# Moving weight rests, diagonals and squares between engines and blocks in a four-stage perceiver layer

## Chip, cores and metric

The kernel runs on all 8 cores of one Trainium2 chip, each core on its own 4 of 32 sequences and with a full copy of the weights. The metric is device time in microseconds of the slowest core.

## What is computed

Three residual layers on a latent x of 32 x 64 x 256, all in float32:

```
x = x + xattn(layernorm(x), ctx)     # 16 query heads, 4 kv heads of 128, keys = 128 context + 64 own, rope, q and k rms-normed
x = x + scan(layernorm(x))           # x_dbl = x @ x_proj.T -> dt_low, B, C;  dt = softplus(dt_low @ dt_w + b)
                                     # h = exp(dt*A) * h + dt*B*x ;  y = h . C + D*x    (256 channels, 16 states)
x = x + ffn(layernorm(x))            # h = h + attn(rmsnorm(h)) (16 heads, causal); then rmsnorm, router, 16 experts top 6, shared expert
```

## The kernel before

A core holds 256 tokens as two tiles of 128 (NT = 2) with 256 features (KD = 2 halves). The work is four blocks in a row: `cross_attention`, `selective_scan`, `self_attention`, `mixture_of_experts`. Each block gives every engine its own instruction list, written out by hand; engines meet by semaphores, and at a block's end all engines meet in a barrier, so nothing of the next block starts before the last engine has ended its list.

**Weights.** 53 pieces (`PIECES`) come through a ring of 12 slots (`SLOTS`). To keep float32 accuracy with the faster matmul format each piece becomes two parts: ScalarE rounds it to `w_high` (`round`, L110), and VectorE or GpSimd makes the rest `w_low = raw - high` (`rest`, L115). `product` (L126) then makes three matmuls where one would do. `XA_SPLITS[s]` says which pieces step s of cross-attention handles: the first list is rounded by ScalarE before its PT copy and rested by VectorE, the second is rounded at the end of the step and rested by GpSimd.

**Cross-attention** has 8 steps (`XA_ORDER`, a kv group and a tile each). In `run(s)` TensorE makes the queries of step s+2 (`project_q`), turns the probabilities (`p_turn`, L837), makes context keys and values (`project_context`), turns queries and keys of s+1, multiplies by values (`values`, L847), makes own keys and values (`project_kv`), the scores of s+1 (`scores`, L828) and the output product with OT. The helpers go round it:

- VectorE: `inverse` (rinv, L586), the ropes of the queries (L552 to L555), **its weight rest**, the PT[1] copy (L619), the context product (L567), the KT copy (L582), the low part of OT (L629), ropes and VS copies of `project_kv`, and `maxima(s + 1)` (L591).
- ScalarE: two `exps` (L457), `normalise(s, 1)` (L463), first list of roundings, PT[0] copy (L482), squares for the norms, QT copy (L449), OT high (L494), second list of roundings.
- GpSimd: `normalise(s, 0)`, which makes PR (L719), `norms(s + 2)` (L699 to L712), then **its weight rests**.

Steps 6 and 7 project nothing new; tile 0's inputs of the scan (`first`, a `ScanInputs`) are made among them. After step 4 VectorE makes two skip products (`skip_diagonals`, L601). The block ends with `positive`, `step_sizes` (dt and u) and the residual of tile 1 on VectorE (L595).

**Scan.** 16 batches of 4 states of one half of one tile, 8 batches a tile. For batch q TensorE makes BX as UT times B on diagonals (`make_input`, L1080) and spreads C (`spread_c`); ScalarE makes four decays exp(A dt) (L994) into a ring of 5; VectorE runs the scan (L1037, `tensor_tensor_scan`) and multiplies with C (`read_out`, L1024); GpSimd adds pairs of states (cs, L1063); TensorE sums into Y (`add_up`). `on_diagonal` is the identity with B in the place of ones: ScalarE makes four of them (L981) for every second batch, since both halves use the same. Between the batches all engines prepare tile 1's inputs (`second`): VectorE `moments` and `normalise`, GpSimd `deviation`, TensorE `turn`, `project`, `expand`, ScalarE `keep`, `low_rank`, `magnitude`, VectorE `split`, `positive`, GpSimd `step_sizes`, TensorE `turn_u`, ScalarE `keep_u`. For tile 0 `turn_u` and `keep_u` stand at the head of this block.

**Self-attention** ends with VectorE adding ACC to X2 for both tiles once `wo_done` has reached the last head. **The experts' block** begins with ScalarE's squares of X2 (L1461), Ln and Exp (rr), VectorE's xn (L1504), TensorE's turns into banks G[1] and U[1], ScalarE's HT high (L1470) and VectorE's XF (L1507) and HT low, each half after ScalarE's; then the router product and `route`, whose steps are chained by `link`, and the 25 units of gate, up and down products. `keep_warm` issues matmuls whose result nobody reads.

Of the kernel before, what the change touches and what calls it, by code (L numbers as in the profile page):

```python
# [22 lines left out]
P = 128  # L23
# [19 lines left out]
HEADS = 16  # L43
# [107 lines left out]
class ScanInputs:  # L151
# [8 lines left out]
    def __init__(self, nc, ctx, X, t, tables):  # L160
# [6 lines left out]
        self.BT = k.sb("BT", [P, DSTATE])  # L167
# [124 lines left out]
XA_SPLITS = [([4], [5]), ([6, 7], [8]), ([9], [10]), ([11], [12]), ([13], [14]), ([15], [16]), ([17], [18]), ([], [])]  # L292
# [3 lines left out]
POOL_RESTS = {1} | {j for _, by_pool in XA_SPLITS for j in by_pool} | set(SA_SPLITS.values())  # L296


def cross_attention(nc, X, xd, d, w, tables, first):
# [6 lines left out]
    with ExitStack() as ctx:  # L306
# [95 lines left out]
        def _(act):  # L402
# [67 lines left out]
            def run(s):  # L470
# [29 lines left out]
                for j in XA_SPLITS[s][1]:  # L500
                    w.round(act, j)

# [19 lines left out]
            act.activation(tables["A"][:], tables["alog"][:], ACT.Exp).then_inc(tables["a_exp"], 1)  # L522

        @block.vector
        def _(dve):
# [78 lines left out]
            def run(s):  # L604
# [8 lines left out]
                for j in XA_SPLITS[s][0]:  # L613
                    w.rest(dve, j)
# [64 lines left out]
        def _(pool):  # L679
# [46 lines left out]
            for s in range(XA_STEPS):  # L726
# [4 lines left out]
                if s == TILE0_LAST + 1:  # L731
                    first.deviation(pool)
                if s + 2 < XA_STEPS:
                    norms(s + 2)
                for j in XA_SPLITS[s][1]:
                    w.rest(pool, j)

        @block.tensor
        def _(pe):
# [188 lines left out]
def selective_scan(nc, X, w, tables, first):  # L928
# [7 lines left out]
    WIDE = 4  # L936
# [4 lines left out]
    ON_POOL = Q - 2  # L941
    with ExitStack() as ctx:
# [7 lines left out]
        UT, on_diagonal = [sb(f"UT{t}", [P, KD, P]) for t in range(NT)], [sb(f"on_diagonal{t}", [P, DSTATE, P]) for t in range(NT)]  # L950
# [7 lines left out]
        consts, b_diagonal, cb_full, decay_full, bx_full, state_full, cy_full, cs_full, y_full, cs_dve = (  # L958
            sem(n) for n in ("consts", "b_diagonal", "cb_full", "decay_full", "bx_full", "state_full", "cy_full", "cs_full", "y_full", "cs_dve"))
# [16 lines left out]
        def _(act):  # L976
            def diagonals(q):
                t, _, states = batch(q)
                act.wait_ge(inputs[t].bc_first, 1)
                for n in states:  # L980
                    last = act.activation(on_diagonal[t][:, n, :], ident[:], ACT.Copy, scale=inputs[t].BT[:, n:n + 1])  # L981
                last.then_inc(b_diagonal, 1)

            diagonals(0)
            first.keep_u(act, M[0], UT[0])
            act.wait_ge(consts, 1)
            for q in range(Q):
# [9 lines left out]
                if q % KD == 0 and q + KD < Q and (q + KD) % PER_TILE:  # L997
                    diagonals(q + KD)
                if q == 0:
                    second.keep(act, M[0])  # L1000
                if q == 2:
                    second.low_rank(act, M[1])
                if q == 4:
# [3 lines left out]
                if q == 6:  # L1007
                    diagonals(PER_TILE)
                    second.keep_u(act, M[1], UT[1])

        @block.vector
        def _(dve):
            for buf in decay:
                dve.memset(buf[:, :, :, 0:1], 0.0)
            dve.wait_ge(tables["a_exp"], 1)
            dve.tensor_scalar(A[:], A[:], -1.0, None, ALU.mult).then_inc(consts, 1)
# [14 lines left out]
            second.normalise(dve)  # L1031
            for q in range(Q):
# [20 lines left out]
        def _(pool):  # L1053
            second.constants(pool)
            second.deviation(pool)

            for q in range(ON_POOL):
# [5 lines left out]
                pool.tensor_tensor(cs[q % RING][:], cy[q % RING][:, 0:2, :], cy[q % RING][:, 2:4, :], ALU.add).then_inc(cs_full, 1)  # L1063

# [688 lines left out]
```

## Time and profile before

| | us |
|---|---|
| median of 3 runs | 301.88 (301.78 to 302.11) |
| profiled execution, its own time | 301.73 |
| its span on the slowest core | 299.7 |
| spans of the 8 cores | 296.7 to 299.7 |
| mean granted clock of the cores | 0.983 to 0.994 |
| busy, TensorE / VectorE / ScalarE / GpSimd | 261.1 / 182.2 / 187.8 / 145.0 |

The span runs from the first to the last instruction of the slowest core; the execution's own time is 2.0 us longer. Busy times are sums over the whole span. The four blocks lie at about 0 to 117.5, 117.8 to 157.1, 157.3 to 233.1 and 233.4 to 297. A granted clock of 1.00 is TensorE's 2.4 GHz.

### The profile page before, as it was taken

To read this page: it belongs to the slowest core of one execution; us is meant where nothing else is said; L and a number is where in the kernel's file an instruction comes from. 1 tells how busy PE (TensorE), PEld (TensorE's weight loads), DVE (VectorE), ACT (ScalarE), POOL (GpSimd) and SP (SyncE) were. 2 spreads that over 40 slices of the span, in tenths; PEclk is the share of its full clock that TensorE was granted. 3 is DMA by queue.
4 is the path that set the end of the run, shared out by engine and by line. 5 is a ranking of instruction groups with operands and counts; after the bars stand their busy time and mean duration, and the time that the engine had idled before them with its cause. 6 is when DMAs were issued, how large, how long until landed. Compare 5 with 4: busy or idle time off the path is not lost. (4 is left out here: it accounts for less than half of the span.)

```text
span 299.7 us, 5536 instructions; the slowest of 8 cores (296.7 to 299.7 us)
## 1 busy us (share of the span) xinstructions
PE 261.1 (87%) x1902; PEld 234.3 (78%) x1902; DVE 182.2 (61%) x417; ACT 187.8 (63%) x595; POOL 145.0 (48%) x152
## 2 busy tenths in 40 slices
PE   5587988889879696888967999999998799999994
PEld 4476967879769585454547899999997689999993
DVE  3677876666697526688984444434443446776762
ACT  3467997787778475798912466555544476566631
POOL 3387595585674441134410376776556034344342
PEclk9869999999999799999999999999999999999999
DMA  5997962620272021100000203432334415563001
GB/s 143 318 328 259 153 173 72 191 76 0 70 209 73 0 71 37 36 2 0 0 0 3 70 2 79 120 81 93 105 107 137 129 54 163 167 190 116 2 1 35
DMA packets 9883, 28.96 MB, mean 97 GB/s; under 512 B 1184, under 2 KB 2592, under 8 KB 9632
## 3 DMA queue, kind: packets, MB, share of 16 engines
q1 hardware_dynamic: 9024, 26.16, 28.5%
q0 software_dynamic: 688, 2.39, 4.0%
q8 instruction: 15, 0.25, 0.3%
q14 instruction: 12, 0.10, 0.1%
q10 hardware_dynamic: 144, 0.07, 0.1%
HBM read 29.13 MB, written 0.26 MB: 98 GB/s over the span
## 5 line engine op out<-in xcount | busy, mean ns | idle before, releaser
L115 POOL TENSOR_TENSOR w_low<-w_raw,w_high 128x1024 fp32r<-128x1024 f32 (+1 forms) x23 | 51.4, 2234 | 14.7 <-ACT w_high L110 13.6
L110 ACT ACTIVATE w_high<-w_raw 128x1024 fp32r<-128x1024 f32 (+1 forms) x53 | 50.1, 947 | 5.4 <-DMA w_raw<-w_attn_dram 5.4
L1581 POOL TENSOR_TENSOR me_HH<-me_hw,me_HH 128x256 fp32r<-128x256 f32 x25 | 22.2, 888 | 38.1 <-ACT me_HH L1487 38.0
L115 DVE TENSOR_TENSOR w_low<-w_raw,w_high 128x768 fp32r<-128x768 f32 (+1 forms) x30 | 34.1, 1138 | 4.3 <-ACT w_high L110 4.2
L126 PE MATMUL sa_J<-sa_HT,w_high 128*128 128x256 f32 x128 | 24.7, 291 | 0.9 <-DVE sa_HT L1285 0.9
L1319 POOL TENSOR_TENSOR sa_PR<-sa_PR,sa_rinv 128x256 f32<-128x256 f32 x16 | 9.8, 613 | 30.2 <-DVE sa_rinv L1262 30.2
L1037 DVE TENSOR_TENSOR_SCAN ss_state<-ss_decay,ss_BX 128x512 f32<-128x512 f32 x16 | 19.4, 1215 | 5.0 <-ACT ss_decay L994 4.5
L126 PE MATMUL me_ACC<-w_high,me_HH 128*128 128x256 f32 x100 | 22.2, 285 | 0.2
L1487 ACT ACTIVATE me_HH<-me_hw 128x256 fp32r<-128x256 f32 x25 | 10.5, 418 | 18.1 <-DVE me_hw L1552 17.7
L126 PE MATMUL xa_J<-w_high,xa_XT 128*128 128x256 f32 (+1 forms) x60 | 19.6, 379 | 1.5 <-DVE xa_XT L544 0.9
L1063 POOL TENSOR_TENSOR ss_cs<-ss_cy 128x256 f32<-128x256 f32 x14 | 10.2, 725 | 21.9 <-DVE ss_cy L1024 21.8
L126 PEld LDWEIGHTS sa_J<-sa_HT,w_high 128*128 128x128 f32 x128 | 19.5, 189 | 1.1 <-DVE sa_HT L1285 1.1
L1209 ACT ACTIVATE sa_PR<-sa_S,sa_nmax 128x128 f32<-128x128 f32 x32 | 11.5, 363 | 14.1 <-DVE sa_nmax L1257 14.1
L994 ACT ACTIVATE ss_decay<-si_dt,A 128x126 f32<-128x126 f32 x64 | 19.3, 385 | 0.0
L126 PE MATMUL me_G<-me_HT,w_high 128*128 128x256 f32 x100 | 18.8, 281 | 0.4 <-ACT me_sg L1481 0.4
L126 PE MATMUL me_U<-me_HT,w_high 128*128 128x256 f32 x100 | 18.7, 279 | 0.0
L837 PE MATMUL xa_T<-ident,xa_PR 128*128 128x128 f32 x64 | 9.7, 279 | 9.7 <-POOL xa_PR L719 9.7
L1552 DVE TENSOR_TENSOR me_hw<-me_C,me_hu 128x256 f32<-128x256 f32 x22 | 9.3, 425 | 14.4 <-PE me_C L1610 14.3
L126 PE MATMUL sa_J<-sa_HT,w_low 128*128 128x256 f32 x64 | 17.9, 280 | 0.0
L126 PEld LDWEIGHTS me_ACC<-w_high,me_HH 128*128 128x128 f32 x100 | 16.9, 188 | 1.0 <-POOL me_HH L1581 0.5
L704 POOL TENSOR_TENSOR xa_t<-xa_t 128x512 f32<-128x512 f32 x8 | 16.2, 2019 | 3.1 <-DVE xa_t L555 3.0
L699 POOL TENSOR_TENSOR xa_qn<-xa_t,xa_rs 128x512 f32<-128x512 f32 (+1 forms) x16 | 15.2, 948 | 4.9 <-ACT xa_rs L429 3.3
(256 smaller groups left out, 852.4 us busy)
## 6 DMA issues: line engine op xcount, KB each, us to landing
w_raw<-w_attn_dram SPq DMA_DIRECT2D x28, 512.0 KB, 6.0
w_raw<-w_moe_dram SPq DMA_DIRECT2D x25, 384.0 KB, 3.8
sel_e<-sel_e_dram POOLq DMA_DIRECT2D x1, 1408.0 KB, 7.8
sel_bc<-sel_bc_dram POOLq DMA_DIRECT2D x1, 768.0 KB, 10.3
xa_ctx_raw<-ctxT_dram SPq DMA_DIRECT2D x2, 256.0 KB, 9.1
plain<-plain_dram SPq DMA_DIRECT2D x1, 324.0 KB, 17.1
X<-x_dram SPq DMA_DIRECT2D x2, 128.0 KB, 6.4
xa_tab<-rope_norm_dram SPq DMA_DIRECT2D x1, 256.0 KB, 7.8
```

Source lines behind the costliest of these rows:

```text
L110: act.activation(self.part(HI, j), self.raw(j), ACT.Copy).then_inc(self.rounded, 1)
L115: engine.tensor_tensor(self.part(LO, j), self.raw(j), self.part(HI, j), ALU.subtract).then_inc(self.ready(j)[0], 1)
L126: last = pe.matmul(out, lhs(a), rhs(b), start=start and (a, b) == THREE[0], stop=stop and (a, b) == THREE[-1], **kw)
L699: return pool.tensor_tensor(qn[s % 2][:, heads, :], t1[s % 2][:, heads, :], rs[s % 2][:, heads, None].broadcast_to([P, heads.stop - heads. ...
L704: pool.tensor_tensor(t1[s % 2][:, 0:4, :], t1[s % 2][:, 0:4, :], t2[s % 2][:, 0:4, :], ALU.add).then_inc(t_sum, 1)
L994: last = act.activation(decay[q % DECAY_RING][:, m, :, 1:], inputs[t].dt[:, half, :].rearrange("p (b l) -> p b l", l=LEN)[:, :, 1:], ACT.E ...
L1037: dve.tensor_tensor_scan(state[q % RING][:].rearrange("p m t -> p (m t)"), decay[q % DECAY_RING][:].rearrange("p m b l -> p (m b l)"), BX[ ...
L1063: pool.tensor_tensor(cs[q % RING][:], cy[q % RING][:, 0:2, :], cy[q % RING][:, 2:4, :], ALU.add).then_inc(cs_full, 1)
L1209: last = act.activation(PR[h % 2][:, t, :], S[h % 2][:, t * P:(t + 1) * P], ACT.Exp, bias=nmax[h % 2][:, t:t + 1], accum_out=rsum[h % 2][: ...
L1319: pool.tensor_tensor(PR[h % 2][:], PR[h % 2][:], rinv[h % 2][:, :, None].broadcast_to([P, NT, P]), ALU.mult).then_inc(pr_full, 1)
L1487: act.activation(HH[i % 2][:, HI], hw[i % 2][:], ACT.Copy).then_inc(hh_hi, 1)
L1581: pool.tensor_tensor(HH[i % 2][:, LO], hw[i % 2][:], HH[i % 2][:, HI], ALU.subtract).then_inc(hh_full, 1)
```

## The change

- Cross-attention: ScalarE rounds pieces 4, 5, then 6 in step 0, and 7, then 8 in step 1 (before: 4, then 5; 6 and 7, then 8). VectorE's rests (one a step: 4, 7, 9, 11, 13, 15, 17) stand after the KT copy, ahead of OT's low part. GpSimd's rests stand right after PR and ahead of `norms`, one step later than before: none in step 0, 5 and 6 in step 1, then 8, 10, 12, 14, 16, 18.
- Exp of A moves from the end of that block's ScalarE list to the end of step 6; GpSimd negates A and makes the first diagonals in that block. `turn_u` and `keep_u` of tile 0 move into it too.
- Scan: GpSimd makes all diagonals, four in one instruction, at the head for batches 2 and 4 and then after the sums of batches 0, 2, 4, 6 and 8 for batches 6, 8, 10, 12 and 14. `keep`, `low_rank`, `magnitude` and `keep_u` of tile 1 stand after decays 2, 3, 5 and 7 (before: 0, 2, 4, 6); `normalise` after the first scan; `expand` at batch 3 (before: 2).
- Experts: squares, Ln and Exp stand at the end of self-attention's block; the addition of tile 0 waits for its own sum only. XF is made second half first, crosswise to ScalarE's HT. `scale(0)` stands inside `route`. 12 `keep_warm` matmuls become 9 (5 of them at the end of self-attention's block).

```diff
+    def diagonals(self, pool, out, states, full):
+        pool.tensor_tensor(out, self.tables["ident"][:][:, None, :].broadcast_to([P, len(states), P]),
+                           self.BT[:, states[0]:states[0] + len(states), None].broadcast_to([P, len(states), P]), ALU.mult).then_inc(full, 1)
...
-XA_SPLITS = [([4], [5]), ([6, 7], [8]), ([9], [10]), ([11], [12]), ([13], [14]), ([15], [16]), ([17], [18]), ([], [])]
+XA_SPLITS = [([4, 5], [6]), ([7], [8]), ([9], [10]), ([11], [12]), ([13], [14]), ([15], [16]), ([17], [18]), ([], [])]
+XA_DVE_RESTS = [[4], [7], [9], [11], [13], [15], [17], []]
+XA_POOL_RESTS = [[], [5, 6], [8], [10], [12], [14], [16], [18]]
...
@@ cross_attention, scalar @@
+                if s == TILE0_LAST + 1:
+                    act.wait_ge(tables["plain_in"], 16 * PLAIN_TABLES)
+                    act.activation(tables["A"][:], tables["alog"][:], ACT.Exp).then_inc(tables["a_exp"], 1)
...
-            act.activation(tables["A"][:], tables["alog"][:], ACT.Exp).then_inc(tables["a_exp"], 1)
+            first.keep_u(act, scan_banks[0])
@@ cross_attention, vector, run(s) @@
-                for j in XA_SPLITS[s][0]:
-                    w.rest(dve, j)
                 bank, n = t_use["p", s, 1]
...
                     k_copy(s + 1)
+                for j in XA_DVE_RESTS[s]:
+                    w.rest(dve, j)
                 dve.wait_ge(ot_hi, s + 1)
@@ cross_attention, gpsimd @@
                     first.deviation(pool)
+                for j in XA_POOL_RESTS[s]:
+                    w.rest(pool, j)
                 if s + 2 < XA_STEPS:
                     norms(s + 2)
-                for j in XA_SPLITS[s][1]:
-                    w.rest(pool, j)
+            pool.tensor_scalar(tables["A"][:], tables["A"][:], -1.0, None, ALU.mult).then_inc(tables["a_exp"], 1)
+            first.diagonals(pool, tables["first_diagonal"][:], list(range(WIDE)), tables["b_diagonal"])
@@ cross_attention, tensor @@
+            pe.wait_ge(first.rz_full, 1)
+            first.turn_u(pe, scan_banks[0])
@@ selective_scan @@
+    DIAGONALS_BEHIND = {0: 6, 2: 8, 4: 10, 6: 12, 8: 14}
...
             second.constants(pool)
+            diagonals(KD)
             second.deviation(pool)
+            diagonals(2 * KD)
             for q in range(ON_POOL):
...
+                if q in DIAGONALS_BEHIND:
+                    diagonals(DIAGONALS_BEHIND[q])
@@ self_attention @@
+            for t in range(NT):
+                act.wait_ge(x2_full, t + 1)
+                last = act.activation(sqs[:, t, :], X2[:, t, :], ACT.Square, scale=DIM ** -0.5, accum_out=msq[:, t:t + 1])
...
-            dve.wait_ge(wo_done, HEADS)
-            for t in range(NT):
-                dve.tensor_tensor(X2[:, t, :], ACC[t][:, 0:DIM], X2[:, t, :], ALU.add)
+            for t, done in enumerate(((acc_first, 1), (wo_done, HEADS))):
+                dve.wait_ge(*done)
+                dve.tensor_tensor(X2[:, t, :], ACC[t][:, 0:DIM], X2[:, t, :], ALU.add).then_inc(x2_full, 1)
@@ mixture_of_experts @@
+            for c, (bank, full) in reversed(list(enumerate(turned))):
+                dve.wait_ge(full, 1)
+                if c == 0:
+                    dve.wait_ge(ht_hi, 1)
+                dve.tensor_scalar(XF[:, c, :], bank[:, 0:TOKENS], ln2[:, c:c + 1], None, ALU.mult).then_inc(xf_full, 1)
```

## Rows read from the trace of the kernel before

**Rows 1.** Stretches between maxima in cross-attention: length, each engine's busy us, clock, DMA.
```profile
36.80:49.10 12.30, 10.53 (x74) 9.39 (x73) 9.30 (x20) 10.16 (x36) 8.30 (x8) 1.00 0.46 121
...
60.60:72.20 11.60, 10.34 (x74) 9.47 (x73) 7.26 (x18) 9.34 (x35) 7.80 (x7) 1.00 0.16 48
...
83.70:95.70 12.00, 10.28 (x74) 9.41 (x73) 10.09 (x19) 9.16 (x35) 6.78 (x7) 1.00 0.46 132
95.70:107.20 11.50, 8.56 (x50) 7.51 (x49) 5.66 (x15) 6.26 (x17) 4.67 (x6) 0.85 0.10 36
```
**Rows 2.** TensorE's waits from 27 to 117.8: total us, times, longest.
```profile
PE xa_T L837 <- POOL xa_PR L719: 9.7, 7, 2.6
```
**Rows 3.** Timeline of GpSimd in cross-attention: start us, us, instruction, idle before it.
```profile
61.57 2.40 POOL L115 TENSOR_TENSOR w_low<-w_raw,w_high 128x1024 fp32r<-128x1024 f32 x1
63.93 0.82 POOL L719 TENSOR_TENSOR xa_PR<-xa_PR,xa_rinv 128x384 f32<-128x384 f32 x1
65.02 2.29 POOL L704 TENSOR_TENSOR xa_t<-xa_t 128x512 f32<-128x512 f32 x1 [0.27 <-DVE xa_t L555]
67.78 1.04 POOL L699 TENSOR_TENSOR xa_qn<-xa_t,xa_rs 128x512 f32<-128x512 f32 x1 [0.47 <-ACT xa_rs L429]
...
84.65 2.40 POOL L115 TENSOR_TENSOR w_low<-w_raw,w_high 128x1024 fp32r<-128x1024 f32 x1
```
**Rows 4.** Timeline of VectorE in cross-attention.
```profile
60.63 1.02 DVE L591 TENSOR_REDUCE xa_nmax<-xa_S 128x2 f32<-128x384 f32 x2
...
64.95 1.22 DVE L115 TENSOR_TENSOR w_low<-w_raw,w_high 128x1024 fp32r<-128x1024 f32 x1
...
68.52 0.42 DVE L567 TENSOR_TENSOR xa_t<-xa_J,xa_tab 128x256 f32<-128x256 f32 x1 [0.46 <-ACT xa_VC L437]
...
70.50 0.69 DVE L629 TENSOR_TENSOR xa_OT<-xa_PO,xa_OT 128x512 fp32r<-128x512 f32 x1 [0.94 <-ACT xa_OT L494]
...
72.18 1.02 DVE L591 TENSOR_REDUCE xa_nmax<-xa_S 128x2 f32<-128x384 f32 x2
...
84.65 2.68 DVE L601 TENSOR_SCALAR diag<-ident,plain 128x128 f32<-128x128 f32 x2
```
**Rows 5.** Timeline of ScalarE in the step from 60.6.
```profile
63.17 0.80 ACT L463 ACTIVATE xa_PR<-xa_PR,xa_rinv 128x192 f32<-128x192 f32 x2 [0.23 <-DVE xa_rinv L586]
63.88 1.04 ACT L110 ACTIVATE w_high<-w_raw 128x1024 fp32r<-128x1024 f32 x1
65.51 0.60 ACT L482 ACTIVATE xa_PT<-xa_T 128x512 f32<-128x512 f32 x1 [0.58 <-PE xa_T L837]
```
**Rows 6.** The scan's state tile: ns min/median/max, first and last start; idle before it.
```profile
L1037 DVE TENSOR_TENSOR_SCAN ss_state<-ss_decay,ss_BX x16: 1208/1216/1221, 120.6 to 152.3; 128x512 f32<-128x512 f32 x16
L1024 DVE TENSOR_TENSOR ss_cy<-ss_CB,ss_state x16: 664/666/684, 124.3 to 154.4; 128x512 f32<-128x512 f32 x16
...
  ACT ss_decay L994: 4.5, 3
```
**Rows 7.** Groups of instructions in the scan block: count, busy us, mean ns, idle before.
```profile
L1063 POOL TENSOR_TENSOR ss_cs<-ss_cy 128x256 f32<-128x256 f32 x14 | 10.2, 725 | 21.9 <-DVE ss_cy L1024 21.8
```
**Rows 8.** Timeline at the border from cross-attention to the scan.
```profile
117.07 0.42 DVE L595 TENSOR_TENSOR X<-xa_ACC,X 128x256 f32<-128x256 f32 x1
...
117.78 1.28 ACT L981 ACTIVATE ss_on_diagonal<-ident,si_BT 128x128 f32<-128x128 f32 x4 [2.37 <-PEq L306]
...
119.22 1.26 ACT L994 ACTIVATE ss_decay<-si_dt,A 128x126 f32<-128x126 f32 x4
```
**Rows 9.** Timeline of ScalarE and VectorE, then a wait of TensorE, at the experts' head.
```profile
233.41 0.42 ACT L1461 ACTIVATE me_sqs<-X 128x256 f32<-128x256 f32 x1 [2.10 <-PEq L1136]
...
234.97 0.62 DVE L1504 TENSOR_SCALAR me_xn<-X,me_rr 128x256 f32<-128x256 f32 x2 [1.84 <-ACT me_rr L1467]
...
236.52 0.48 DVE L1507 TENSOR_SCALAR me_XF<-me_G,plain 128x256 f32<-128x256 f32 x1 [0.93 <-ACT me_HT L1470]
...
PE me_G L126 <- ACT me_sg L1481: 0.4, 1, 0.4
```

More of the change, by code:

```diff
@@ L928, in selective_scan @@
 def selective_scan(nc, X, w, tables, first):
-    WIDE = 4
     PER_HALF = DSTATE // WIDE
@@ L976, in _ @@
         def _(act):
[L977 to L986, printed above, removed]
+            act.wait_ge(tables["a_exp"], 2)
             for q in range(Q):
@@ L1006, in _ @@
                     second.logarithm(act)
-                if q == 6:
-                    diagonals(PER_TILE)
-                    second.keep_u(act, M[1], UT[1])
+                if q == 7:
+                    second.keep_u(act, M[1])
         @block.vector
@@ L1040, in _ @@
                     read_out(q - 1)
+                else:
+                    second.normalise(dve)
                 if q == 3:
@@ L1053, in _, with diagonals @@
         def _(pool):
+            def diagonals(q):
+                t, _, states = batch(q)
+                pool.wait_ge(inputs[t].bc_first, 1)
+                inputs[t].diagonals(pool, on_diagonal[q // KD][:], states, b_diagonal)
             second.constants(pool)
+            diagonals(KD)
             second.deviation(pool)
+            diagonals(2 * KD)
             for q in range(ON_POOL):
@@ L1074, in make_input @@
             def make_input(q):
-                t, half, states = batch(q)
+                t, half, _ = batch(q)
                 pe.wait_ge(b_diagonal, q // KD + 1)
@@ L1079, in make_input @@
                     pe.wait_ge(state_full, q - BB_RING + 1)
[L1080 removed]
+                pe.matmul(BX[q % BB_RING][:, :], inputs[t].UT[:, half, :], on_diagonal[q // KD][:], start=True, stop=True).then_inc(bx_full, 1)
             def spread_c(q):
@@ L1101, in _ @@
             pe.wait_ge(tables["diag_full"], 1)
-            first.turn_u(pe, M[0])
-            for q in range(2):
-                spread_c(q)
             pe.wait_ge(first.xf_full, 2)
@@ L1107, in _ @@
                 make_input(q)
-            second.turn(pe, M[0])
+            for q in range(2):
+                spread_c(q)
             skip(0)
@@ L1118, in _ @@
                     add_up(q - 2)
+                if q == 0:
+                    second.turn(pe, M[0])
                 if q == 1:
                     second.project(pe, M[1])
-                if q == 2:
+                if q == 3:
                     second.expand(pe, M[0])
@@ L1555, in _ @@
             route()
-            for i in range(FREE_UNITS):
+            for i in range(1, FREE_UNITS):
                 scale(i)
```

75 lines of the change are left out of this document (40 added, 35 removed).

## The prediction, made before the change was run

> **What bounds the kernel now.** I read four things in this order: the stretches between one start of the score maxima and the next in cross-attention, TensorE's waits there, the timelines of the three helper engines over one such step, then the scan's state instruction and the two block borders.
>
> In cross-attention a step lasts 11.5 us where nothing special falls in it and 12.0 to 12.3 in two of them; TensorE works 10.3 us of each [rows 1]. Its bubble is one wait of about 1.4 us a step (9.7 us, 7 times, the longest 2.6) for GpSimd's normalised probabilities PR [rows 2]. They are late because GpSimd is still in a weight rest: that starts at 61.57 and lasts 2.40, and PR follows at 63.93 [rows 3], though ScalarE, whose half of the normalising needs a rinv that VectorE makes later, began at 63.17 [rows 5]. In step 6, from 95.7 on, the granted clock was 0.85, so part of the stretch ran at the 1.2 GHz level, around that longest bubble [rows 1, 2].
>
> In the scan VectorE is the engine to watch. It starts 16 scans from 120.6 to 152.3, 2.11 us apart; one batch costs it only about 1.72 (scan 1.22 and product 0.67, each overlapping the next by some 0.08), and it sat waiting 4.5 us in 3 places for ScalarE's decays [rows 6]. ScalarE makes four decays in 1.26 us, and every second batch also four diagonals in 1.28 [rows 8].
>
> **The change, part by part.**
>
> *Cross-attention steps.* Let M be the start of the maxima, 60.63. I go round the loop that remains when GpSimd's rest no longer stands ahead of PR. M to ScalarE's own normalise (63.17, behind its exps) 2.54, to the weight rounding 0.71, and from there to the earliest PT copy 0.95 (the rounding's 1.04 less overlap) [rows 4, 5]. From the PT copy (65.51) to VectorE's context product (68.52) 3.01, because that waits for ScalarE's squares. Product and KT copy end at 69.56 (0.94 of idle before 70.50), so the next instruction could start at 69.48: 0.96. **Here the new code puts VectorE's rest**, 1.22 less overlap, 1.14, where VectorE used to sit idle for 0.94. Then low OT to the next maxima, 72.18 − 70.50 = 1.68 [rows 4]. Sum 2.54+0.71+0.95+3.01+0.96+1.14+1.68 = **10.99 us** against 11.55. TensorE alone would need about 10.2 (11.55 less its bubble), so it now waits 0.8, and the loop of ScalarE and VectorE sets the step. PR is ready by M + 2.54 + 0.82, and TensorE's turn of it (0.7 to the copy) by M + 4.1, just ahead of the PT copy at M + 4.2. What is late next is the PT copy, and behind it all that ScalarE has queued.
>
> Step by step, against the old stretches. Step 0 had no GpSimd rest in its way; it gets a second rounding ahead of the PT copy (+0.95) and the rest in the loop (+0.8): **+1.7**. Step 1: GpSimd rests pieces 5 and 6 (2 × 2.35) and goes straight on to the rope sum, which VectorE's rest then meets. What that costs, a row shows: two skip products of VectorE, SBUF to SBUF, started together with a GpSimd rest of 2.40 and took 2.68 instead of some 0.4 [rows 3, 4]; they waited the rest out. I take +0.9 on 10.99, against 12.3: **−0.4**. Steps 2 to 4: 3 × −0.56 = **−1.7**. Step 5: 12.0 before, now without that collision: **−1.0**. Step 6: the bubble falls from 2.6 to about the 1.3 that left the clock at 1.00 in the step from 60.6, −1.3; the 8.56 us of TensorE work at clock 0.85 then run at full clock, −1.2; but GpSimd's rest of piece 16 now starts right after the deviation, and VectorE's normalise waits it out, +0.5: **−2.0**. Step 7: PR no longer sits behind piece 18, −0.3. Border: the residual ended at 117.49 and ScalarE began at 117.78, so a border costs 0.29 [rows 8]; now the turn of u and keep_u (some 0.4 each) come ahead of it and end 0.55 behind the residual. The two make **+0.25**. Together **−3.1 us** at the start of the scan block.
>
> The Trainium skill (SBUF — State Buffer, "Who interferes with whom") calls such a collision an exclusive lock of a port pair that VectorE and GpSimd share, held for the whole instruction by whichever issues first. The trace agrees (2.68 us beside 2.40). If the two shared the bandwidth instead, the +0.9 and the +0.5 would go and the whole sum below would be 1.4 larger.
>
> *Scan block.* ScalarE loses 32 diagonals, 8 × 1.28 = 10.2 us. Counting from the border: TensorE can start make_input at 0.2 and the scan follows it by 1.23, so the first scan stands at 1.4; before, 120.6 − 117.8 = 2.8, behind diagonals and UT. Then 15 batches at 1.72 = 25.8, since ScalarE needs only 1.21 a batch and has five decay buffers. On top, VectorE's side jobs for tile 1: split 0.9 and positive 0.6. The normalise takes the place of the product that batch 0 hasn't; GpSimd issues diagonals(4) right after the deviation (2.0 to 3.05), and VectorE, free at 2.6, waits to 3.15; the second scan is at 3.1 all the same. One stall stays: positive sits at batch 4, but magnitude now follows decay 5 on ScalarE and expand comes at batch 3 on TensorE; I get its input at 11.8 and VectorE free at 11.05, 0.75. Last scan at 1.4 + 25.8 + 1.5 + 0.75 = 29.5, against 152.3 − 117.8 = 34.5 [rows 6, 8]: **−5.0 us**.
>
> GpSimd's new instruction, 128x512 with both inputs spread, isn't in the trace. Below: not under the 1.04 of the product of the same size with one spread input; above: the 2.29 of the sum of that size, waiting included [rows 3]. I take 1.04, whose form is nearest. With two sums of 0.73 [rows 7] GpSimd then has 2.5 of 3.4 us in a pair of batches, so it hides. At 2.29 it has 3.75: five pairs lose 0.32 each and the head 2 × 1.25, 4.1 in all.
> The Trainium skill (GPSIMD Engine Reference, "Elementwise — side-by-side cycle accounting") has about 2.6 cycles an element for tensor_tensor at 1.2 GHz; as an estimate from that page 512 elements are 1.1 us, and the sum would stay as it is.
>
> *Experts' border.* Before, squares began at 233.41, after the border, and xn at 234.97, 1.56 after the first square and so 1.15 after the second (0.42 each, back to back). Now the square of tile 0 runs while VectorE adds tile 1; the adds ended 0.28 ahead of the old first square, so the second starts at about 233.1, Exp is done at 234.2, and a border of 0.29 follows: xn at 234.5, −0.45. XF is made in the bank that ScalarE isn't in, so one of its two steps of 0.48 less overlap no longer stands behind HT, −0.4. scale(0) between the links lets gates(2) go, which waited 0.4 for sg and then for hu: −0.2 [rows 9]. **−1.1**. The keep_warm matmuls dropped lay in waits. The rest of the route comes 0.5 later; its reader, the transpose of cw, stands behind 1.4 us of gates(2).
>
> **Sum.** −3.1 − 5.0 − 1.1 = −9.2 us against the profiled execution's 301.73 us (span 299.7 and 2.0 outside it): 292.5. The median is 0.15 above that execution, so **292.7 us**.
>
> **Rivals.**
> - *TensorE's floor is reached.* VectorE's rest finds room after all (OT arrives later than I think): five steps at 10.2, another −4.0, 288.7. For it: the 0.94 of idle there. Against: the loop's sum. 12%.
> - *Cross-attention gains nothing*: the rest ahead of low OT and the collisions cost what GpSimd's order gives, 295.8. For it: a margin of only 0.56 a step. 18%.
> - *Tile 1's inputs are late.* Each stands one batch later in the new order; if ScalarE waits for project and expand as it does now, VectorE loses 3 of its old 4.5 us again: 295.7. 14%.
> - *GpSimd becomes the scan's bound*, and the kernel is slower. Diagonals of D us cost 5 × (D − 1.97) + 2 × (D − 1.04); that eats the 9.2 us from D = 3.0 on, and at D = 3.5 it is 12.6 us, 305.3. For it: both inputs are spread. Against: 1.04 and 2.29 are the nearest rows. 5%, of which 2% close to D = 3.0.
> - My forecast, 290.5 to 295: 51%.
>
> Same means within 0.2% (0.6 us), about what a measurement of this kernel can tell from no change. All cases but GpSimd's are faster, 95%; same 2%; slower 3%. The range runs from TensorE's floor, 288.5, to the upper bound of the diagonals, 292.7 + 4.1, so 297.
>
> **What would show it.** Right: TensorE's wait for PR under 1 us a step; steps 2 to 5 near 11.0; VectorE's rest directly ahead of low OT without idle time; clock 1.00 in step 6; the first scan 1.4 after the border and the last 29.5; a normalise of over 0.5 us in the scan's head; diagonals of 1.0 to 1.1; xn 0.3 after Exp. Wrong: steps at 10.2 or at 11.5, waits of VectorE for decays above 3 us in sum, diagonals over 2 us.

## The result and the profile after

The changed kernel takes **295.44 us** (median of 4 runs, 294.56 to 295.53); the kernel before took 302.0 beside it (301.78 to 302.48). The ratio is 0.977, 95% interval 0.974 to 0.979: 2.3% faster, 6.6 us where 9.2 were forecast. The profiled execution took 295.53 us. Its slowest core is now another one, so everything below compares core 2 after with core 2 before: its span went from 299.7 to 292.1.

First the spans and clocks of the changed kernel's cores:

```profile
core 2: 292.1 us, clock 0.978
core 4: 290.4 us, clock 0.988
core 5: 293.2 us, clock 0.971
```

Then stretches of the changed kernel, in the columns of [rows 1]: steps 1, 4 and 6 of cross-attention on core 2 and the scan from its first to its last state instruction; behind them step 6 on core 4, and on core 0.

```profile
38.60:50.41 11.81, 11.14 (x79) 10.10 (x78) 7.88 (x17) 9.17 (x34) 10.47 (x9) 1.00 0.46 138
72.01:82.81 10.80, 10.30 (x73) 9.44 (x72) 6.86 (x17) 9.16 (x34) 6.73 (x7) 1.00 0.20 61
93.61:104.38 10.77, 7.95 (x42) 6.71 (x41) 7.44 (x13) 5.78 (x16) 4.74 (x6) 0.84 0.07 28
116.60:144.09 27.49, 26.16 (x166) 16.62 (x164) 26.94 (x36) 19.89 (x69) 17.14 (x22) 1.00 0.04 16
...
93.56:103.21 9.65, 6.46 (x42) 5.34 (x41) 7.35 (x14) 5.78 (x16) 4.73 (x6) 1.00 0.03 11
...
93.50:105.26 11.76, 8.94 (x41) 7.46 (x39) 7.45 (x14) 5.78 (x16) 4.74 (x6) 0.71 0.08 31
```

Steps 2 to 5 take 10.80 each (11.5 and 12.0 before [rows 1]). **Step 6 is the surprise**: 10.77 where about 9.4 was forecast, its clock at 0.84 in spite of the smaller bubble. One core kept the clock and took 9.65; core 0 lost more of it and took 11.76. Over the eight cores the step has a mean of 10.80. Where the clock stayed, 9.65 is 0.25 from the forecast.

Where the time of core 2 went, by stage:

| stage | before | after | difference | forecast |
|---|---|---|---|---|
| step 0 | 10.39 | 12.10 | +1.7 | +1.7 |
| step 1 | 12.26 | 11.81 | −0.45 | −0.4 |
| steps 2 to 4 | 34.63 | 32.40 | −2.2 | −1.7 |
| step 5 | 12.02 | 10.80 | −1.2 | −1.0 |
| **step 6** | 11.42 | 10.77 | **−0.65** | −2.0 |
| maxima 7 to first scan | 13.45 | 12.22 | −1.2 | −1.15 |
| first to last scan | 31.64 | 27.49 | −4.15 | −3.6 |
| self-attention, to its final adds | 75.0 | 74.8 | −0.2 | 0 |
| adds to the router's maximum | 6.18 | 5.65 | −0.5 | −0.9 |
| **router's maximum to the experts' last adds** | 57.43 | 58.51 | **+1.1** | −0.2 |

The two lines in bold miss by 1.35 and 1.3 us, and the rest is close. On the slowest core, 5, the granted clock also fell at the end of the scan (0.50 from 147 to 149.6 us) and stayed low into the head of self-attention (0.62 between 149.6 and 155). From the last scan instruction to self-attention's final adds that core took 81.25 us, core 2 79.93; 0.8 of the 1.3 lie in self-attention.

The timelines show the new order. First VectorE on core 2 in step 4, then GpSimd there, then TensorE's largest waits; the releasers answer to [rows 2 to 4].

```profile
77.24 0.69 DVE L627 COPY xa_PT<-xa_T 128x512 f32<-128x512 f32 x1 [1.47 <-PE xa_T L852]
79.20 0.42 DVE L577 TENSOR_TENSOR xa_t<-xa_J,xa_tab 128x256 f32<-128x256 f32 x1 [1.27 <-ACT xa_VC L444]
79.54 0.55 DVE L592 COPY xa_KT<-xa_T 128x384 f32<-128x384 f32 x1
80.00 1.22 DVE L115 TENSOR_TENSOR w_low<-w_raw,w_high 128x1024 fp32r<-128x1024 f32 x1
81.14 0.68 DVE L639 TENSOR_TENSOR xa_OT<-xa_PO,xa_OT 128x512 fp32r<-128x512 f32 x1
```

```profile
73.79 0.83 POOL L729 TENSOR_TENSOR xa_PR<-xa_PR,xa_rinv 128x384 f32<-128x384 f32 x1 [0.80 <-DVE xa_rinv L596]
74.58 2.39 POOL L115 TENSOR_TENSOR w_low<-w_raw,w_high 128x1024 fp32r<-128x1024 f32 x1
76.92 1.28 POOL L714 TENSOR_TENSOR xa_t<-xa_t 128x512 f32<-128x512 f32 x1
```

```profile
PE xa_T L852 <- POOL xa_PR L729: 5.0, 6, 1.9
```

PR comes first now, its waits halved (9.7 to 5.0 us). VectorE's rest runs into the low OT with no gap, while 1.47 and 1.27 us of idle stand elsewhere in the same step.

In step 6, GpSimd's rest and VectorE's normalise for the scan, then TensorE:

```profile
98.08 2.34 POOL L115 TENSOR_TENSOR w_low<-w_raw,w_high 128x1024 fp32r<-128x1024 f32 x1
```

```profile
98.31 2.26 DVE L196 TENSOR_SCALAR si_xn<-X,si_mv,si_rstd 128x256 f32<-128x256 f32 x1
101.95 0.56 DVE L592 COPY xa_KT<-xa_T 128x384 f32<-128x384 f32 x1 [1.39 <-PE xa_T L832]
```

```profile
96.28 1.39 PE L852 MATMUL xa_T<-ident,xa_PR 128*128 128x128 f32 x8 [1.89 <-POOL xa_PR L729]
98.53 1.04 PE L823 MATMUL xa_T<-ident,xa_qn 128*128 128x128 f32 x4 [0.86 <-ACT xa_PT L489]
99.37 1.06 PE L862 MATMUL xa_PO<-xa_PT,xa_VC 128*128 128x256 f32 x2
```

The normalise, 0.4 us of work, took 2.26: it waited out the rest, 1.9 us. That is VectorE's wait; the 0.5 of the forecast was what the step would lose by it. And the query turn takes 1.04 us for four transposes that took 0.60 in step 4, so TensorE ran at the 1.2 GHz level. The experiments separate the two.

The scan's head, GpSimd and VectorE:

```profile
116.91 1.03 POOL L276 TENSOR_TENSOR ss_on_diagonal<-ident,si_BT 128x512 f32<-128x512 f32 x1
```

```profile
116.60 1.22 DVE L1044 TENSOR_TENSOR_SCAN ss_state<-ss_decay,ss_BX 128x512 f32<-128x512 f32 x1 [0.75 <-PE ss_BX L1098]
117.74 0.39 DVE L196 TENSOR_SCALAR si_xn<-X,si_mv,si_rstd 128x256 f32<-128x256 f32 x1
118.04 1.21 DVE L1044 TENSOR_TENSOR_SCAN ss_state<-ss_decay,ss_BX 128x512 f32<-128x512 f32 x1
126.48 0.61 DVE L253 TENSOR_SCALAR si_rz<-ss_M,plain 128x128 f32<-128x128 f32 x2 [0.44 <-ACT si_az L247]
```

First scan 1.5 us after ScalarE's start in the block (115.09), diagonals 1.03, no wait for a decay any more, one stall of 0.44 at positive. The normalise took its usual 0.39: the diagonals ended at 117.94, 0.2 us after it began, and their records overlap by that much without a delay.

### The profile page after: what moved, and what is told of

It is laid out like the page before. It is cut to its first block and busy times, and to the rows that moved or that the text cites. A ratio compares the mean times of both kernels' runs of the same rounds, so it can differ in the third digit from the quotient of the medians.

```text
span 293.2 us, 5510 instructions; the slowest of 8 cores (290.4 to 293.2 us)
## 1 busy us (share of the span) xinstructions
PE 263.4 (90%) x1900; PEld 238.6 (81%) x1900; DVE 178.4 (61%) x415; ACT 178.4 (61%) x563; POOL 151.7 (52%) x161
## 5 line engine op out<-in xcount | busy, mean ns | idle before, releaser
L115 POOL TENSOR_TENSOR w_low<-w_raw,w_high 128x1024 fp32r<-128x1024 f32 (+1 forms) x24 | 53.7, 2240 | 7.3 <-ACT w_high L110 6.2
L115 DVE TENSOR_TENSOR w_low<-w_raw,w_high 128x768 fp32r<-128x768 f32 (+1 forms) x29 | 31.9, 1101 | 4.0 <-ACT w_high L110 4.0
L1513 ACT ACTIVATE me_HH<-me_hw 128x256 fp32r<-128x256 f32 x25 | 10.4, 418 | 19.0 <-DVE me_hw L1582 18.7
L1229 ACT ACTIVATE sa_PR<-sa_S,sa_nmax 128x128 f32<-128x128 f32 x32 | 11.5, 363 | 14.1 <-DVE sa_nmax L1285 14.1
L464 ACT ACTIVATE xa_PR<-xa_S,xa_nmax 128x192 f32<-128x192 f32 x32 | 13.0, 421 | 7.6 <-DVE xa_nmax L601 7.6
L1285 DVE TENSOR_REDUCE sa_nmax<-sa_S 128x2 f32<-128x256 f32 x16 | 6.8, 425 | 17.5 <-PE sa_S L1380 17.5
L1261 ACT ACTIVATE sa_OT<-sa_PO 128x256 fp32r<-128x256 f32 x16 | 6.2, 385 | 16.6 <-PE sa_PO L1426 16.6
```

The source lines that it names most:

```text
L115: engine.tensor_tensor(self.part(LO, j), self.raw(j), self.part(HI, j), ALU.subtract).then_inc(self.ready(j)[0], 1)
L464: act.activation(PR[b][:, pair, :], S[b][:, pair, :], ACT.Exp, bias=nmax[b][:, pair:pair + 1], accum_out=rsum[b][:, pair:pair + 1]).then_i ...
L1229: last = act.activation(PR[h % 2][:, t, :], S[h % 2][:, t * P:(t + 1) * P], ACT.Exp, bias=nmax[h % 2][:, t:t + 1], accum_out=rsum[h % 2][: ...
L1513: act.activation(HH[i % 2][:, HI], hw[i % 2][:], ACT.Copy).then_inc(hh_hi, 1)
```

## The experiments

Ratios are to the kernel before, each with its 95% interval; the kernel after stands at 0.977 (0.974 to 0.979).

**32 spare bytes (0.972, 0.970 to 0.975).** The change keeps sqs, msq, me_rr and me_eps allocated from self-attention on. This moved HT and HH from addresses 32 past a multiple of 128 bytes to multiples of 128. One line undoes it:

```
+        sb("spare", [P, 8])
         self_attention(nc, X, X2, d, w, tables)
```

> The kernel after with 32 bytes of unused memory allocated ahead of self-attention's tensors. The four new small tensors of the change moved all of self-attention's and the experts' tensors from addresses that are 32 more than a multiple of 64 bytes to multiples of 64; the spare bytes undo that and nothing else. Theory 'placement' (TensorE's matmuls in the experts' units run 2.4% slower at full clock because of where HT and HH lie): pitch of a unit back from 2.28 to 2.22 us, adds of self-attention to final adds 1.1 us shorter (58.5 to 57.4 from the router's top), median 1.1 us below the kernel after's 295.4, so 294.3. Rival 'order' (the experts' loss comes from the new order of the experts' border or from the sixth-batch GpSimd work): no change, 295.4.

The experts' loss was placement. Below, the 25 activations sg of the experts' units (shortest, median and longest in ns, first and last start), in the kernel after and then with the spare bytes.

```profile
L1507 ACT ACTIVATE me_sg<-me_G x25: 357/361/384, 231.8 to 284.2; 128x256 f32<-128x256 f32 x25
```

```profile
L1507 ACT ACTIVATE me_sg<-me_G x25: 354/363/386, 231.0 to 282.2; 128x256 f32<-128x256 f32 x25
```

And the up-projection's matmuls among the groups by line (sum, mean ns of one), in the kernel after and with the spare bytes:

```profile
L126 PE MATMUL me_U<-me_HT,w_low 128*128 128x256 f32 x50 | 14.1, 283 | 0.0
```

```profile
L126 PE MATMUL me_U<-me_HT,w_low 128*128 128x256 f32 x50 | 14.0, 280 | 0.0
```

From first to last sg 52.4 us went back to 51.2 (before: 51.3), and a unit, from the starts of two sg fifteen units apart, from 2.275 to 2.216. From the router's maximum to the last adds it is 57.34 (58.51 in the kernel after, 57.43 before), so the experts' own share of the change there (scale(0)) is worth 0.1 us. Another 0.2 came back earlier: from the last scan instruction to self-attention's final adds, cores at full clock took 79.9 us in the kernel after and 79.7 to 79.8 here.

**Unused matmuls in step 6 (0.971, 0.969 to 0.973).** TensorE's wait for the scan's first bank (`refill`) moves ahead of them.

```
+                if s == TILE0_LAST + 1:
+                    refill(pe, j_use["scan0"], J_act, J_dve)
+                    keep_warm(pe, scan_banks[0], ident, 10)
                 p_turn(s, 0)
...
+                if s == TILE0_LAST + 1:
+                    keep_warm(pe, scan_banks[0], ident, 4)
                 if s + 1 < XA_STEPS:
                     q_turn(s + 1)
```

> The kernel after with 10 unused matmuls ahead of TensorE's wait for the probabilities in cross-attention's step 6 and 4 ahead of the query turn of the same step. They compute nothing that is read. Theory 'clock' (step 6 is 10.8 us because TensorE's granted clock falls there on seven of eight cores; core 4 kept it and took 9.65): clock 1.00 on all cores, step 6 at 9.6 to 9.7 everywhere, 1.1 us less on most cores and 2 us on cores 0 and 3, median 294.3. Rival 'VectorE's locked normalise sets the step': no change, or some tenths longer because the matmuls delay the turn.

Core 0, whose step took 11.76:

```profile
93.58:103.20 9.62, 9.35 (x70) 8.54 (x70) 7.34 (x13) 5.78 (x16) 4.77 (x6) 1.00 0.05 20
```

All eight cores have a step of 9.6, with VectorE's normalise still locked out by GpSimd's rest. So the clock was the loss.

**The normalise ahead of GpSimd's rest (0.977, 0.975 to 0.979).**

```
                     first.deviation(pool)
+                    pool.wait_ge(first.xn_full, 1)
```

> The kernel after with GpSimd's rest of piece 16 made to wait until VectorE has normalised tile 0 for the scan (step 6), so that the normalise doesn't meet it. Both theories: the normalise takes 0.4 us and not 2.26. Theory 'lock sets step 6': the step gets 1.4 to 1.8 us shorter. Theory 'clock sets step 6': TensorE reaches the turn of xn at 101.7, 1.1 us after the locked normalise ended, so where the clock falls the step stays at 10.8; where it doesn't (one core of eight) at most 0.3 is gained, and VectorE's own rest then meets GpSimd's: median 295.4, within 0.3.

No gain in the median, as the clock theory has it: the step still took 9.15 to 11.67 depending on the core, and the clock fell in it on seven of eight. By core it says more. Where the clock stayed, on core 1, the step took:

```profile
92.89:102.04 9.15, 6.30 (x43) 5.40 (x42) 5.65 (x13) 5.84 (x16) 4.76 (x6) 1.00 0.07 28
```

With the locked normalise and the clock at 1.00 it was 9.65 (core 4 of the kernel after). The lock thus costs the step 0.5 us at full clock, as forecast: TensorE's turn of xn waited 0.37 for it there. Where the clock fell late in the step, on core 7 (0.84), it took 10.71 against 10.69, nothing gained. On four more cores, at 0.82 and 0.83, it took 9.70 to 10.01, less than the 10.8 expected; there the clock fell 2.3 to 3.5 us after the start of the step, on core 7 4.8 us after it. What the lock would have cost on those four isn't shown.

**VectorE's rest at its old place (0.990, 0.988 to 0.992).** The two lines that rest XA_DVE_RESTS[s] move up:

```
+                for j in XA_DVE_RESTS[s]:
+                    w.rest(dve, j)
                 bank, n = t_use["p", s, 1]
                 dve.wait_ge(T_full[bank], n + 1)
```

> The kernel after with VectorE's weight rests of cross-attention back ahead of the second PT copy, where they were before the change, while GpSimd's stay ahead of the norms. Theory 'loop' (the rest stands in the only path that sets steps 2 to 5): the stretch from KT copy to low OT loses 1.1 us, what is late next is TensorE or the PT copy behind GpSimd's rest, and steps 2 to 5 go from 10.8 to 10.2 (TensorE's work), 2.4 us in all for four steps, steps 0 and 1 gain too: median 292 to 293. Rival 'the lock': at the old place the rest meets GpSimd's rest (74.6 to 76.9 in the step from 72.0), waits it out, and the PT copy comes 0.8 later; then the step stays at 10.8 or gets 0.3 longer: median 295.4 or more.

Both, in different steps. Steps 3 to 5 fell to 10.53, so the rest does stand in the loop. But step 1 took about 16 us and step 2 12.4. VectorE, then GpSimd, core 2, step 1:

```profile
40.85 5.84 DVE L115 TENSOR_TENSOR w_low<-w_raw,w_high 128x1024 fp32r<-128x1024 f32 x1
```

```profile
39.68 4.70 POOL L115 TENSOR_TENSOR w_low<-w_raw,w_high 128x1024 fp32r<-128x1024 f32 x2
44.33 1.26 POOL L714 TENSOR_TENSOR xa_t<-xa_t 128x512 f32<-128x512 f32 x1
45.73 1.86 POOL L709 TENSOR_TENSOR xa_qn<-xa_t,xa_rs 128x512 f32<-128x512 f32 x1
```

An instruction of 1.22 us took 5.84: it waited through two rests and the sum behind them, and got in only when GpSimd paused at 45.59. Then GpSimd's product of 1.04 waited for it, 1.86. In step 2 it took 3.45, through one rest and the sum. Step 3 went the other way; GpSimd, then VectorE:

```profile
67.52 2.40 POOL L115 TENSOR_TENSOR w_low<-w_raw,w_high 128x1024 fp32r<-128x1024 f32 x1
69.88 2.25 POOL L714 TENSOR_TENSOR xa_t<-xa_t 128x512 f32<-128x512 f32 x1
```

```profile
69.28 1.72 DVE L115 TENSOR_TENSOR w_low<-w_raw,w_high 128x1024 fp32r<-128x1024 f32 x1
```

Here GpSimd had no pause between its rest and its sum either, but VectorE got in right behind the rest, and it was the sum that waited (2.25 instead of 1.27). Steps 4 and 5 are the same.

**VectorE's rest between PT copy and context product (0.961, 0.958 to 0.963).**

```
+REST_LATE = {1, 6}
...
                 dve.tensor_copy(PT[1][:], ...).then_inc(T_read[bank], 1)
+                for j in () if s in REST_LATE else XA_DVE_RESTS[s]:
+                    w.rest(dve, j)
```

> The kernel after with VectorE's rest directly behind its second PT copy (ahead of the context product) in steps 0 and 2 to 5; steps 1 and 6 as in the kernel after. With the rest ahead of the PT copy, steps 3 to 5 were 10.53 and it took 1.73 us, because it waited for GpSimd's rest to end. Behind the PT copy it meets GpSimd's rope sum, which ends 0.3 later. Theory 'loop': the product is late by 0.15 and the low OT comes 1.0 earlier, TensorE becomes the bound: steps 2 to 5 at 10.2 to 10.35, step 0 at 11.0, in all 2.5 to 3.3 us less: median 292.1 to 293. Rival 'the lock turned round': GpSimd's product qn now waits for VectorE's rest and is late for TensorE's turn: steps of 10.5 to 10.8, median 294.3 to 295.4.

Steps 1 and 6 keep the rest where the kernel after has it. Better than either place: steps 0 and 2 to 5 are 11.24, 10.3, 10.5, 10.1 and 10.1. VectorE and then GpSimd in step 3, and that step as a whole:

```profile
65.63 0.69 DVE L628 COPY xa_PT<-xa_T 128x512 f32<-128x512 f32 x1 [0.96 <-PE xa_T L855]
66.24 1.22 DVE L115 TENSOR_TENSOR w_low<-w_raw,w_high 128x1024 fp32r<-128x1024 f32 x1
67.37 0.42 DVE L578 TENSOR_TENSOR xa_t<-xa_J,xa_tab 128x256 f32<-128x256 f32 x1
```

```profile
66.49 1.86 POOL L712 TENSOR_TENSOR xa_qn<-xa_t,xa_rs 128x512 f32<-128x512 f32 x1 [0.32 <-ACT xa_rs L437]
```

```profile
59.97:70.44 10.47, 10.47 (x75) 9.90 (x75) 6.96 (x18) 9.00 (x35) 7.56 (x7) 1.00 0.16 53
```

TensorE is busy for the whole step, so this is its floor. The lock now hits GpSimd's product (1.86), which nobody waits for. The steps give 3.1 us, which is also what core 2's span lost; the median fell by 5.0, more than the 2.5 to 3.3 expected. Part of that is the clock, not the move: in step 6 the worst core took 10.8 us here and 11.8 in the kernel after.

**The weight part undone (0.985, 0.982 to 0.987).** XA_SPLITS and the places of both engines' rests as before:

```
+XA_SPLITS = [([4], [5]), ([6, 7], [8]), ([9], [10]), ...
+XA_DVE_RESTS = [a for a, _ in XA_SPLITS]
+XA_POOL_RESTS = [b for _, b in XA_SPLITS]
```

> The kernel after with the weight part of the change undone: roundings and rests of cross-attention in their old steps and places (GpSimd's behind the norms, VectorE's ahead of the PT copy). The scan's and the experts' parts stay. Theory 'the parts add up': steps as before, 10.4, 12.3, 3 x 11.5, 12.0, 11.4, against 12.1, 11.8, 4 x 10.8, 10.8: 2.6 to 2.9 us longer, median 298.2. Rival 'cross-attention gained nothing, the scan did all': 295.4.

2.2 us longer than the kernel after by the medians, 2.4 by the ratios, where 2.6 to 2.9 was expected: the parts add up, and the rival is out. The old steps came back (10.4, 12.3, 3 × 11.55, 12.0, and 9.8 to 11.4 in step 6, by the core).

**Diagonals twice (0.979, 0.976 to 0.982).**

```
+                pool.tensor_tensor(twin[q // KD][:], ident..., BT..., ALU.mult)
                 inputs[t].diagonals(pool, on_diagonal[q // KD][:], states, b_diagonal)
```

> The kernel after in which GpSimd makes each of the scan's diagonals but the first twice, the first time into a tensor that nobody reads. It has 2.08 us per pair of batches for them instead of 1.04, and with the two sums of 0.72 3.5 us of 3.43. Theory 'near the bound' (the prediction's formula, 5 x 0.11 + 2 x 1.04): 2.6 us longer, median 298.0. Rival 'slack absorbs it' (each diagonal is made ahead of need): scans 1.71 apart as before and at most 0.5 us longer, 295.9.

Between the two and nearer slack: from the first scan to the last it took 0.8 to 0.9 us longer on each core, and that arose in the head (1.1 between the first two scans), GpSimd first, then VectorE:

```profile
117.97 1.04 POOL L1067 TENSOR_TENSOR ss_twin<-ident,si_BT 128x512 f32<-128x512 f32 x1
```

```profile
118.04 1.12 DVE L196 TENSOR_SCALAR si_xn<-X,si_mv,si_rstd 128x256 f32<-128x256 f32 x1 [0.24 <-POOL si_rstd L192]
```

Here the collision that was forecast for the changed kernel does take place: a diagonal starts 0.07 us ahead of the normalise and it takes 1.12.

**Five groups of diagonals back on ScalarE (0.997, 0.996 to 0.999).**

```
+    BY_SCALAR = {0: 6, 3: 8, 4: 10, 6: 12, 8: 14}
...
+                        last = act.activation(on_diagonal[ahead // KD][:, m, :], ident[:], ACT.Copy, scale=...)
```

> The kernel after in which ScalarE again makes the last five of the scan's eight groups of diagonals (behind the decays of batches 0, 3, 4, 6 and 8), as activations of 128x128; the first three stay with GpSimd, and the new order of tile 1's inputs stays too. ScalarE gets 5 x 1.28 = 6.4 us back, on 16 x 1.21 of decays and 2.9 of tile 1's steps: 28.7 us of the 29 from the border to the last decay that is needed. Theory 'ScalarE's diagonals set the scan': VectorE waits for decays again, 1.0 to 3 us in all, median 296.5 to 298.4. Rival 'the new order of tile 1's inputs made the gain': no such waits, 295.4.

301.0 us: the whole gain of the scan goes, more than forecast. From the start of the first scan to that of the last product it takes 34.2 to 36.1 us by the core, 33.8 in the kernel before, 29.7 after. The waits for decays are back. One cost is the experiment's own: to keep the groups in order ScalarE waits for GpSimd's third one, ahead of decay 1.

```profile
DVE ss_state L1052 <- ACT ss_decay L1007: 4.6, 4, 2.4
...
ACT ss_on_diagonal L1026 <- POOL ss_on_diagonal L276: 1.7, 1, 1.7
```

So it shows that the diagonals on ScalarE undo the gain with the new order of tile 1's inputs kept, not the exact price of one group.

**Operands at 64 past a multiple of 128 (0.970, 0.967 to 0.972).**

> The kernel after with unused bytes allocated at three places, so that TensorE's moving operands begin 64 past a multiple of 128 bytes: XT, CT and OT of cross-attention (were at 32), HT and HH of self-attention and the experts (were at 0), self-attention's OT stays at 64. The weights lie at 0. From the traces of before, after and the run with 32 spare bytes, the starts of the 128x256 matmuls lie 120 ns apart with the operand at 0, 117 at 32, 118 at 96 and 113 at 64 (self-attention's OT in the kernel after). Theory 'distance from the weights' address': 113 to 114 ns in the experts, a unit of 2.15 us against 2.275, 3 us less there, up to 1.7 us less in self-attention, little in cross-attention, whose steps TensorE doesn't set: median 291 to 292. Rival 'only 0 is bad': as with 32 spare bytes, 117 ns, 293.9. Rival 'OT is fast for another reason': 294 to 295.4.

The theory of a distance falls: a unit takes 2.233 us, more than the 2.216 at 32. Router to last adds is 57.6, 0.3 more than with the operands at 32, so the rival's 117 ns is nearly met. But the stretch ahead of it got shorter: from the last scan to self-attention's final adds, cores at full clock took 79.3 us, against 79.7 to 79.8 with HT at 32. So the best place for the experts isn't the best for self-attention.

**The kernel before with 32 spare bytes (0.997, 0.995 to 0.999).**

> The kernel before, with 32 bytes of unused memory allocated ahead of self-attention's tensors and nothing else changed. It moves HT and HH from 32 past a multiple of 64 bytes to a multiple of 64 (and of 128), where the kernel after has them. Theory 'placement': a unit of the experts takes 2.275 us instead of 2.216, the stretch from the router's top to the final adds 1.1 us more than the kernel before's 57.4, steps and scan unchanged: 0.3% to 0.5% slower than the kernel before, 303. Rival 'the slower units belong to something else in the changed kernel': same as before.

The expectation had the address wrong: from 32, the kernel before moves to 64 past a multiple of 128, not to a multiple of 128. What it gives is 2.233 a unit, the same as the run above at the same residue though 2 KB further down. Router to last adds is 57.7, 0.3 longer than before, where 1.1 was expected. And the kernel was not slower but 0.3% faster: from the last scan to self-attention's final adds it took 79.5 us instead of 80.1, on cores at full clock. That is more than the 0.3, so moving the same tensors cost in one block and paid in the other. Sg activations, at 64 in both kernels, first to last 51.5 and 51.6:

```profile
L1509 ACT ACTIVATE me_sg<-me_G x25: 357/365/387, 231.7 to 283.2; 128x256 f32<-128x256 f32 x25
```

```profile
L1481 ACT ACTIVATE me_sg<-me_G x25: 356/363/384, 239.0 to 290.6; 128x256 f32<-128x256 f32 x25
```

**All that paid, in one kernel (0.952, 0.950 to 0.955).** 32 spare bytes, warm step 6, the rest between the copies, and piece 5 rested by VectorE in step 0.

```
-XA_DVE_RESTS = [[4], [7], [9], ...
+XA_DVE_RESTS = [[4, 5], [7], [9], ...
-XA_POOL_RESTS = [[], [5, 6], [8], ...
+XA_POOL_RESTS = [[], [6], [8], ...
```

> Four edits to the kernel after in one: 32 spare bytes ahead of self-attention, unused matmuls in step 6, VectorE's rest directly behind the PT copy in steps 0 to 5, and the rest of piece 5 on VectorE in step 0 instead of GpSimd in step 1. If the gains of the single runs add up: -1.3 (bytes), -4.8 (rest), -1.2 (step 6) and for piece 5 another -1.3 (step 1 from 11.8 to about 10.4, since GpSimd then has one rest and VectorE's doesn't meet the sum): median 286.8 to 288. Rival 'the granted clock falls elsewhere when TensorE's bubbles move': step 6 or the head of self-attention takes the gain back, 289 or more.

287.6 us, in the range expected. On core 2 the steps are 11.25, 10.3, 10.5, 10.3, 10.1, 10.1 and 9.6, 5.8 us less than in the kernel after, and the experts' stretch is 1.2 shorter. The rival came true in part: at the end of the scan the clock fell on five cores, against three in the kernel after.

**The same with a warm tail of the scan (0.950, 0.948 to 0.953).** This run has two edits: in step 6 GpSimd's rest also waits for the normalise (the line shown above), and 11 unused matmuls stand at the end of the scan, 5 of them ahead of these:

```
+            for q, n in ((Q - 2, 4), (Q - 1, 2)):
+                keep_warm(pe, M[1], ident, n)
                 add_up(q)
```

> The combined kernel with two more edits: GpSimd's rest of piece 16 waits for the scan's normalise of tile 0 (no gain by itself, where step 6 ran at half clock), and 11 unused matmuls in TensorE's waits at the end of the scan. Theory: with the clock at full speed in step 6 the locked normalise is on the path, 0.3 to 0.5 us less; and the clock no longer falls at the head of self-attention, where it did on one to three of eight cores of each run (0.6 to 1.1 us of the slowest core): 0.5 to 1.2 us below the combined kernel. Rival: the lock moves to VectorE's own rest of piece 17 and the cores that kept their clock gain nothing: same as the combined kernel.

286.9 us, the best of the study, 8.6 us below the kernel after. Core 2 from 139 to 145 us, in the combined kernel, then with the tail (whose scan ends 2 us later on that core, as it began later):

```profile
139.00:145.00 6.00, 4.66 (x20) 4.10 (x21) 3.65 (x12) 0.89 (x4) 0.16 (x3) 0.54 0.00 0
```

```profile
139.00:145.00 6.00, 4.97 (x45) 4.70 (x44) 4.72 (x11) 0.00 (x0) 0.84 (x4) 1.00 0.00 0
```

The clock fell there on five of eight cores of the combined kernel and on none with the tail. From the last scan to self-attention's final adds these five took 80.4 to 81.1 us and the other three 79.8; with the tail all eight took 79.7 to 79.8. So it is worth 0.6 to 1.3 us where the clock fell. Step 6 became 0.12 longer (9.72), by the other edit: VectorE's rest of piece 17 now met GpSimd's of piece 16. The intervals of the two kernels overlap, so the gain in the time of the whole kernel (0.7 us) isn't shown by the times alone.

## Why the prediction was right, and where it was not

*Direction, range and mechanism* came out: faster, 295.4 in 288.5 to 297. The median is 2.7 us above the forecast of 292.7, just outside the likeliest case's own 290.5 to 295.

*Steps 0 to 5.* The sum round the loop gave 10.99; 10.80 was measured, and the rest stood in it without idle. Two runs confirm the loop: with the rest out of it the steps fall to 10.1 to 10.5, and in one of them TensorE is then busy throughout, close to the floor of 10.2 that was named. The rival that this floor would be reached at once falls. The rival "cross-attention gains nothing" falls with the weight part undone (+2.4 us). The collision in step 1 came (2.23 us for that rest, +1.0 over the other steps; +0.9 was taken).

*Step 6: the step that failed.* "The 8.56 us of TensorE work at clock 0.85 then run at full clock, −1.2" rested on one comparison: a bubble of 1.3 had left the clock alone in the step from 60.6. But step 6 has no projections for a later step; TensorE works 6.46 us of 9.65 at full clock, against 10.3 of 10.8 in step 4, and waits 1.89 and 0.86 within 4.1 us. The clock fell on seven cores of eight. The bubble was mis-sized with it, 1.89 for 1.3. Unused matmuls gave 9.6 on all cores, 0.2 from the forecast's 9.4. The Trainium skill (TensorE: Matmul & The Clock Gate, "What's actually happening") treats the clock as a matter of how busy the array is kept; the rows agree, 0.84 against 1.00 with unused matmuls in the waits as the difference. Why core 4 kept its clock with the same two waits, 1.89 and 0.86, no run here shows. The lock's 0.5 was right where the clock stayed (9.65 with it, 9.15 without); where the clock fell late in the step it was hidden (10.69 and 10.71).

*The scan.* −5.4 from the last maxima on, −4.75 forecast. The diagonals cost 1.03 (1.04 taken), the last scan starts 29.0 after ScalarE's start in the block (29.5), with a stall of 0.44 (0.75). The collision of the normalise with diagonals(4) was forecast (a normalise of over 0.5 us) and did not come: it took 0.39. The end of the diagonals was forecast a little too late, 3.05 instead of 2.85 after the border. In the run with diagonals made twice it came. The rival "GpSimd becomes the bound" falls: even 2.08 us a pair costs 0.9, not the 2.6 of the formula, and those 0.9 are the collision in the head; the groups are made six batches ahead. The rival "tile 1's inputs are late" falls too: no wait for a decay is left.

*The experts.* xn came 0.36 earlier (0.45 forecast), XF 0.17 (0.4), gates(2) 0.1 (0.2): 0.6 of 1.1. **What the sum did not have at all** is the placement, +1.1 us. The changed kernel allocates four tensors (sqs, msq, me_rr, me_eps) ahead of self-attention's, and no term was made of that.

*The slowest core.* The sum was made on one core. The result is the slowest of eight, each with its own luck with the clock: it was core 5, 1.1 us longer than core 2, for the reason given under the table.

The Trainium skill (SBUF — State Buffer, "Who interferes with whom") has it that issue order decides who blocks, and that a VectorE instruction with at most one SBUF input, outside two modes that use both port pairs, doesn't contend. On the second the traces agree: the PT copy out of PSUM at 77.24 took its usual 0.69 beside GpSimd's sum. On the first they agree for the instruction that is running, but not for the next one: in the run with the rest at its old place GpSimd's sum of 44.33 began 3.5 us after VectorE's rest of 40.85 and still ran ahead of it, while in step 3 the rest went first.

## What to carry to other kernels

When work is moved out of the way of one engine, lay both engines' SBUF-to-SBUF instructions of a step on one time axis: the gap to look for is one where the other is idle, and a rest of 1.2 us in the wrong gap took 5.8 and made its step some 4 us longer. Where the granted clock fell in a stretch, don't book its return from a smaller stall alone: look at what share of the stretch TensorE will work; a few unused matmuls in its waits are a cheap remedy. And treat a new persistent tensor as a change of every address behind it: compare one inner matmul's duration before reading anything into a stage that got slower.

## What the runs showed of the hardware that was not expected

**TensorE's pace depends on where its operand lies.** With the weights at a multiple of 128 bytes, at full clock, an experts' unit took 2.275 us with HT and HH at 0 (modulo 128), 2.216 at 32 and 2.233 at 64. Two kernels each gave the same value at 32 and at 64, but their addresses of the experts' HT lie 2048 bytes apart, so the period may be longer than 128. It is up to 2.7% of a stage that is nearly all matmul. Residue 96 wasn't tried, nor was HT moved without HH. In self-attention the pattern is another: with HT at 64 the stretch up to its final adds was the shortest (79.3 us against 79.7 to 79.8 at 32 and 79.9 at 0, in kernels that differ only in unused bytes; self-attention's OT moved too), and matmuls of w_low with OT took 277 ns at 64 in the kernel after and 280 at 64 in another kernel. The law behind it stays open.

**VectorE can be passed over while GpSimd issues without a pause.** In one run it waited through three instructions (5.84 us) and through two (3.45), not to the end of the one that was running. In later steps of the same run it got in between two such instructions (1.72), on all eight cores. What decides between the two stays open.

**Cores with the same program lose the clock differently.** Step 6 took 9.65 to 11.76 us within one execution, and the time of the kernel is that of the slowest core.
